# Capsule routing on gathered rows: the first remainders move from GpSimd to VectorE, by blocks, through a PSUM bank

### What is the reference?

```python
u = (lut[seq] @ s_w + s_b)              # 512 users x 200 items, 4 capsules x 128
for _ in range(3):
    c = softmax(where(mask == 0, -10000, capsule_b), axis=1)
    v = squash(einsum('bks,bksd->bkd', c, u))
    capsule_b = capsule_b + einsum('bksd,bkd->bks', u, v)
w = softmax(einsum('bd,bkd->bk', lut[seq[:, -1]], v))
score = einsum('bk,bkd->bd', w, v) @ emb_table.T     # 12500 items
```

### What was edited?

GpSimd's loop only issues gathers. For each block TensorE multiplies the upper halves of its rows by the bf16 identity into `logits_ps[1]`, one matmul of up to 512 columns (`spread_high`). VectorE subtracts this from the rows (`split_high`), and `split_low` follows. In the order the three stages stand together where `split_low` stood, for each of the ten blocks. A spread waits for the rows of its block and for the previous block's subtraction, as all use one bank.

```diff
-spread_factor:0.0 add_parts:0.0 masked_sum:0.0 split_low:1.0 scale:0.0 turn:1.0
...
+high:0.0 turn_copy_odd:0.4 mid:0.0 low:0.0 spread_bias:0.0 square:0.0 turn_back:0.0 log:0.0 one_plus:0.0 back_copy:0.0
+length:0.0 project:0.0 denominator:0.0 inverse:0.0 factor:0.0 spread_factor:0.0 add_parts:0.0 masked_sum:0.0
+spread_high:1.0 split_high:1.0 split_low:1.0 scale:0.0 turn:1.0 peak:0.0 shift:0.0 turn_copy_even:1.0 first:1.0
...
+        def high_ps(j):
+
+            return logits_ps[GROUPS - 1][:, 0:BLOCK_TILES[j] * D].rearrange("p (t d) -> p t d", d=D)
...
-            for n in range(GROUPS * TILES + ROWS_UNDER_WAY):
+            for n in range(GROUPS * TILES):
                 g, t = divmod(n, TILES)
                 before = n - ROWS_UNDER_WAY
                 if before >= 0:
                     pool.wait_ge(rows_landed[before % (ROWS_UNDER_WAY + 1)], 16 * (before // (ROWS_UNDER_WAY + 1) + 1))
...
-                if before >= 0:
-                    nc.gpsimd.tensor_tensor(exact[:, before, 1, :], exact[:, before, 0, :], high_half(exact[:, before, 0, :]),
-                                            ALU.subtract).then_inc(rest_ready, 1)
...
-                if stage == "split_low":
+                if stage == "split_high":
 
                     here = tiles_of(g, i)
-                    dve.wait_ge(rest_ready, tiles_to(g, i))
+                    dve.wait_ge(high_spread, g * BLOCKS + i + 1)
+                    nc.vector.tensor_tensor(exact[:, here, 1, :], exact[:, here, 0, :], high_ps(i), ALU.subtract).then_inc(rest_ready, 1)
+                elif stage == "split_low":
+
+                    here = tiles_of(g, i)
+                    dve.wait_ge(rest_ready, g * BLOCKS + i + 1)
...
-                if stage == "first":
+                if stage == "spread_high":
+
+                    wait_rows(pe, tiles_to(g, i))
+                    if g == i == 0:
+                        pe.wait_ge(ident16_ready, 1)
+                        pe.wait_ge(grams_copied, 4)
+                    else:
+                        pe.wait_ge(rest_ready, g * BLOCKS + i)
+                    mm(high_ps(i), ident16[:, :], high_half(exact[:, tiles_of(g, i), 0, :]), True, True).then_inc(high_spread, 1)
+                elif stage == "first":
```

More of the change, by code:

```diff
@@ L103 @@
 ORDER_TEXT = """
[L104 to L123, removed]
@@ L124 @@
-score:0.1 score_copy:0.0 total:1.1 invert:1.1 score:0.2 coefs:1.1 score_copy:0.1 coef_low:1.1 routes:1.1 shares:1.1
+newest:0.0 masked_first:0.0 newest_copy:0.0 share_bias:0.0 spread_high:0.0 split_high:0.0 split_low:0.0 turn:0.0
+turn_copy_even:0.0 first:0.0 turn_copy_odd:0.0 masked_first:1.0 share_bias:1.0 spread_high:0.1 split_high:0.1
+split_low:0.1 turn:0.1 turn_copy_even:0.1 first:0.1 turn_copy_odd:0.1 spread_high:0.2 split_high:0.2 split_low:0.2
+turn:0.2 turn_copy_even:0.2 first:0.2 turn_copy_odd:0.2 spread_high:0.3 split_high:0.3 split_low:0.3 first:0.3
@@ new lines @@
+turn:0.3 turn_copy_even:0.3 first:0.4 sum:0.0 capsules:0.0 spread_high:0.4 split_high:0.4 split_low:0.4 turn:0.4
+high:0.0 turn_copy_odd:0.4 mid:0.0 low:0.0 spread_bias:0.0 square:0.0 turn_back:0.0 log:0.0 one_plus:0.0 back_copy:0.0
+length:0.0 project:0.0 denominator:0.0 inverse:0.0 factor:0.0 spread_factor:0.0 add_parts:0.0 masked_sum:0.0
+spread_high:1.0 split_high:1.0 split_low:1.0 scale:0.0 turn:1.0 peak:0.0 shift:0.0 turn_copy_even:1.0 first:1.0
+exp:0.0 turn_copy_odd:1.0 total:0.0 invert:0.0 coefs:0.0 coef_low:0.0 routes:0.0 shares:0.0 share_bias:0.1 sum:0.1
@@ new lines @@
+spread_high:1.1 split_high:1.1 split_low:1.1 capsules:0.1 turn:1.1 high:0.1 mid:0.1 turn_copy_even:1.1 first:1.1
+turn_copy_odd:1.1 square:0.1 spread_bias:0.1 low:0.1 log:0.1 one_plus:0.1 turn_back:0.1 length:0.1 denominator:0.1
+back_copy:0.1 inverse:0.1 factor:0.1 project:0.1 spread_factor:0.1 masked_sum:0.1 spread_high:1.2 split_high:1.2
+split_low:1.2 add_parts:0.1 turn:1.2 scale:0.1 turn_copy_even:1.2 first:1.2 turn_copy_odd:1.2 accumulate:0.1
+spread_high:1.3 split_high:1.3 split_low:1.3 peak:0.1 first:1.3 shift:0.1 turn:1.3 exp:0.1 total:0.1
@@ new lines @@
+turn_copy_even:1.3 invert:0.1 first:1.4 coefs:0.1 sum:1.0 capsules:1.0 spread_high:1.4 split_high:1.4 split_low:1.4
+coef_low:0.1 turn:1.4 high:1.0 shares:0.1 mid:1.0 routes:0.1 low:1.0 square:1.0 turn_copy_odd:1.4 turn_back:1.0
+log:1.0 one_plus:1.0 sum:0.2 spread_bias:1.0 back_copy:1.0 length:1.0 project:1.0 denominator:1.0 inverse:1.0
+factor:1.0 spread_factor:1.0 add_parts:1.0 masked_sum:1.0 share_bias:0.2 scale:1.0 capsules:0.2 peak:1.0 shift:1.0
+exp:1.0 square:0.2 total:1.0 invert:1.0 log:0.2 coefs:1.0 length:0.2 coef_low:1.0 match:0.2 routes:1.0 shares:1.0
@@ new lines @@
+one_plus:0.2 denominator:0.2 inverse:0.2 factor:0.2 attend:0.2 share_bias:1.1 sum:1.1 capsules:1.1 match_sum:0.2
+high:1.1 mid:1.1 low:1.1 square:1.1 least:0.2 turn_back:1.1 spread_bias:1.1 log:1.1 one_plus:1.1 back_copy:1.1
+length:1.1 project:1.1 attention:0.2 denominator:1.1 inverse:1.1 factor:1.1 gain:0.2 spread_factor:1.1 add_parts:1.1
+masked_sum:1.1 final:0.2 scale:1.1 accumulate:1.1 final_copy:0.2 score:0.0 peak:1.1 shift:1.1 exp:1.1 score:0.1
+score_copy:0.0 total:1.1 invert:1.1 score:0.2 coefs:1.1 score_copy:0.1 coef_low:1.1 routes:1.1 shares:1.1
@@ L331, in capsule_routing @@
         rows_cleared = sem("rows_cleared")
-        rest_ready, low_ready = sem("rest_ready"), sem("low_ready")
+        high_spread, rest_ready, low_ready = sem("high_spread"), sem("rest_ready"), sem("low_ready")
         turn_ready = sem("turn_ready")
@@ L487, in _ @@
                     pool.wait_ge(rows_landed[before % (ROWS_UNDER_WAY + 1)], 16 * (before // (ROWS_UNDER_WAY + 1) + 1))
[L488 to L492, removed]
-                if before >= 0:
-                    nc.gpsimd.tensor_tensor(exact[:, before, 1, :], exact[:, before, 0, :], high_half(exact[:, before, 0, :]),
-                                            ALU.subtract).then_inc(rest_ready, 1)
+                nc.gpsimd.indirect_dma_start(
+                    out=exact[:, n, 0, :], out_offset=None, in_=table,
+                    in_offset=bass.IndirectOffsetOnAxis(ap=index[:, g, t:t + 1], axis=0), bounds_check=ITEMS - 1, oob_is_err=False
+                ).then_inc(rows_landed[n % (ROWS_UNDER_WAY + 1)], 16)
             with overflowed(pool):
```

### What does the profiler show before the change?

How to read it: one execution, slowest core, us unless ns; L and a number is a source line. 1 busy time by engine, 2 the same in 40 slices (tenths; PEclk the granted TensorE clock), 3 DMA queues, 4 the chain that set the end, 5 groups by cost and what they waited for, 6 DMA issues and landing times.

```text
span 122.4 us, 2613 instructions; the slowest of 8 cores (119.2 to 122.4 us)
## 1 busy us (share of the span) xinstructions
PE 72.7 (59%) x866; PEld 47.6 (39%) x866; DVE 42.9 (35%) x173; ACT 27.5 (23%) x86; POOL 52.4 (43%) x71
## 2 busy tenths in 40 slices
PE   0002997570405666555267968986787999399400
PEld 0001666440405525455046865955374263133000
DVE  2376400212112144362057256657456313312200
ACT  4042114100101203021014024314051237412200
POOL 6071788988889888898884000000000000000000
PEclk9999999755555555555555555555555599967985
DMA  0160011011110111101112999999810142524740
GB/s 9 26 201 5 16 48 31 16 31 31 38 27 18 30 29 34 36 18 37 30 31 42 298 260 281 284 300 301 295 71 0 45 180 87 219 72 159 217 92 8
DMA packets 6420, 12.09 MB, mean 99 GB/s; under 512 B 1265, under 2 KB 3057, under 8 KB 6402
## 3 DMA queue, kind: packets, MB, share of 16 engines
q1 hardware_dynamic: 5056, 9.65, 25.3%
q0 software_dynamic: 1056, 1.57, 5.1%
q10 hardware_dynamic: 290, 0.65, 1.9%
HBM read 9.23 MB, written 3.20 MB: 102 GB/s over the span
## 4 chain that ended last, share of the span: by engine, by line
PE 37%; issue 15%; POOL 13%; DVE 13%; DMA 7%; another core or an unknown queue 4%; ACT 3%; DVEq 1%; SPq 0%; POOLq 0%; ACTq 0%
POOL exact L489 10%; PE turned L927 10%; PE logits_ps L927 7%; PE sums_bank L927 7%; PE turned L995 6%; PE capsules_bank L927 6%; DMA exact<-in_table,index 4%; POOL exact L494 3%; DMA seq<-in_seq 2%; PE sums_bank L1034 1%; DVE exact L727 1%; DVE top L682 1%; DVE keys L684 1%; ACT outst L612 1%
## 5 line engine op out<-in xcount | busy, mean ns | idle before, releaser
L489 POOL DMA_INDIRECT exact<-in_table,index x32 | 34.4, 1075 | 8.0 <-issue 5.1
L995 PE MATMUL turned<-ident,exact 128*128 128x128 bf16 x96 | 11.9, 309 | 11.6 <-DVE exact L727 11.3
L927 PE MATMUL turned<-tableT_sb,final 128*32 128x448 f32 (+1 forms) x112 | 15.2, 678 | 1.6 <-ACT final L606 1.3
L995 PEld LDWEIGHTS turned<-ident,exact 128*128 128x128 bf16 x96 | 9.4, 141 | 16.0 <-issue 15.8
L494 POOL TENSOR_TENSOR exact<-exact 128x128 f32<-128x128 f32 x32 | 13.1, 412 | 1.2 <-DMA exact<-in_table,index 0.5
L727 DVE TENSOR_TENSOR exact<-exact 128x512 f32<-128x512 f32 (+1 forms) x10 | 5.9, 592 | 19.1 <-POOL exact L494 19.1
L555 ACT COPY partsT<-turned 128x384 f32<-128x384 f32 x8 | 3.8, 478 | 28.8 <-PE turned L995 28.3
L927 PE MATMUL capsules_bank<-w_gram,sums 128*32 128x256 f32 (+1 forms) x48 | 5.8, 538 | 5.2 <-DVE sums L740 3.6
L612 ACT COPY outst<-turned 128x448 f32<-128x448 f32 (+1 forms) x11 | 5.8, 529 | 9.6 <-PE turned L927 9.6
L927 PEld LDWEIGHTS turned<-tableT_sb,final 128*32 128x32 f32 x112 | 4.1, 125 | 9.6 <-issue 9.4
L735 DVE COPY partsT<-turned 128x384 f32<-128x384 f32 x8 | 4.5, 557 | 9.3 <-PE turned L995 9.3
(11 more groups left out here) (125 smaller groups left out, 104.3 us busy)
## 6 DMA issues: line engine op xcount, KB each, us to landing
tableT_sb<-in_tableT SPq DMA_DIRECT2D x20, 312.5 KB, 8.8
scores<-outst SPq DMA_DIRECT2D x12, 224.0 KB, 3.3
exact<-in_table,index POOLq DMA_INDIRECT x32
scores<-outst SPq DMA_DIRECT2D x2, 218.5 KB, 4.3
params<-in_params ACTq DMA_DIRECT2D x1, 322.0 KB
consts<-in_consts ACTq DMA_DIRECT2D x1, 306.0 KB, 3.7
seq<-in_seq SPq DMA_DIRECT2D x2, 25.0 KB, 2.5
row_params<-in_row_params ACTq DMA_DIRECT2D x1, 2.5 KB
```

What stands on the lines that cost most here:

```text
L489: nc.gpsimd.indirect_dma_start(out=exact[:, n, 0, :], out_offset=None, in_=table, in_offset=bass.IndirectOffsetOnAxis(ap=index[:, g, t:t + ...
L927: return nc.tensor.matmul(out_, lhsT, rhs, start=start, stop=stop, skip_group_check=True)
L995: last = nc.tensor.transpose(dst[:, j * P:(j + 1) * P], part(g * TILES + pair * PAIR + j // X_PARTS, j % X_PARTS), ident16[:, :])
```

### How fast was the old version?

| what | before |
|---|---|
| measured, median of 3 (lowest to highest) | 122.78 us (122.53 to 122.94) |
| profiled execution, span | 122.4 us (cores 119.2 to 122.4) |
| PE, DVE, ACT, POOL busy | 72.7, 42.9, 27.5, 52.4 us |
| gathers on GpSimd, L489 | 32, 34.4 us, mean 1075 ns |
| first remainders on GpSimd, L494 | 32, 13.1 us, mean 412 ns |
| second remainders on VectorE, L727 | 10, 5.9 us, mean 592 ns |
| granted TensorE clock, 30 to 94 us | 0.50 of full speed |

### What did the forecast say?

Bound by GpSimd's gathers and first remainders up to 40 us, then by the chain through TensorE and VectorE. 122.8 - 4.5 + 3.4 = 121.7 us, lowered to 121.4 for work hidden in waits; range 118.9 to 123.5.

### What happened to the run time?

Run time went up by 26.8%.

| what | before | after |
|---|---|---|
| measured, median | 122.66 us (122.23 to 122.94, 4 runs) | 155.57 us (155.29 to 155.76, 4 runs) |
| ratio after to before | | 1.268 (95% interval 1.262 to 1.273) |
| profiled execution, span | 122.4 us | 153.9 us |
| spans of cores 0 to 3 | 119.2 to 122.4 us | 122.5 to 124.0 us |
| spans of cores 4 to 7 | 119.7 to 120.8 us | 152.2 to 153.9 us |

The kernel became 27% slower, where 121.4 us was forecast. There are two losses: four cores are 30 us behind the other four, and those other four are themselves slower than before. The distance between the dies is no accident of one execution: in all four, cores 4 to 7 took 152.2 to 154.1 us and cores 0 to 3 took 122.2 to 124.0 us.

The account below looks back on a forecast made before the run.

Parts of the forecast that it names:

- the faster gather stream: GpSimd without its subtraction: each gather takes 1.38 us (mean 1.08 plus gap 0.30) instead of 1.68, with three under way.
- The strongest way to the other side: The 5.4 us stall before a sum recurs or grows, or added engine handovers cost 5 us, not 3.4: 123.9 us.
- Group 0 starts earlier: Gather 15 starts near 32.8 us instead of 36.35; first sums' last matmuls run at about 37, not 41.71: 4.5 us off.
- What the spreads give back: Spreads and VectorE subtractions in the chain, at blocks 0.4, 1.0, 1.3 and 1.4, plus 0.2 on TensorE: 3.4 us added.
- The table load isn't on the path: The table's load starts some 8 us earlier, but scores wait for the final vector rather than for it; no gain counted.

### Why was the prediction wrong?

**The main cause: the shorter gaps between gathers.** The prediction took the faster gather stream for pure gain, "1.38 us, which three under way just allow". With GpSimd's subtraction gone the gathers start 1.34 us apart on average instead of 1.64, and while they run TensorE's completions (the semaphore updates that report a finished matmul) reach the other engines up to 22.8 us late on one of the two dies of four cores: a matmul that ends at 29.2 us raises its semaphore at 51.0. All four cores of that die end at 152.2 to 153.9 us against 122.5 to 124.0 on the other. With an unused subtraction put back behind each gather, and nothing else, the ratio to the kernel before fell from 1.268 to 1.078 (131.4 us); with only two gathers under way, and no arithmetic on GpSimd, it was 1.072 (130.6 us); with all the new matmuls taken out and the pace kept the kernel took 146.3 us, with completions up to 31.8 us late. So the pace of the gathers sets off the stall, which needs neither the new matmuls nor the lack of arithmetic on GpSimd. It is a matter of odds and not of a sharp limit: with gathers 1.29 to 1.42 us apart in 12 of 12 executions some core fell 20 us or more behind the other die, at 1.60 to 1.75 us in 3 of 28.

**The sign was in the trace before, and was named as a risk of 5 us.** The strongest way to the other side was a stall, released by something that the profile doesn't name, that "recurs or grows", at 123.9 us. It was this mechanism: on core 2 before, the completion of the sums' matmuls was 3.7 us late. But the prediction tied its growth to the earlier load of the table. No completion is late after 59.4 us on core 7, where that load runs at some 300 GB/s; it is the gathers. And it was sized by its old length, where the new pace made it 30 us.

**Group 0 starts earlier: right in its direction, a little too large.** The last gather of group 0 was to start near 32.8 us and to land by 36.7, the first sums were to be ready 4.5 us earlier. On core 0, of the die that isn't held up (an undisturbed core), that gather started at 31.84 us and had landed by 34.4. The copy of group 0's first sums moved from 42.59 to 38.80 us, 3.8 us; on the other three undisturbed cores it came at 39.6 to 40.4, so 2.2 us at the least. The row of the kernel before (core 5) and that of after (core 0), from ScalarE's timeline:

```profile
42.59 0.19 ACT L563 COPY sums<-sums_bank 128x32 f32<-128x32 f32 x1 [0.27 <-PE sums_bank L927]
...
69.68 0.19 ACT L563 COPY sums<-sums_bank 128x32 f32<-128x32 f32 x1 [0.27 <-PE sums_bank L927]
```

```profile
38.80 0.19 ACT L566 COPY sums<-sums_bank 128x32 f32<-128x32 f32 x1 [0.27 <-PE sums_bank L935]
...
73.87 0.19 ACT L566 COPY sums<-sums_bank 128x32 f32<-128x32 f32 x1 [0.27 <-PE sums_bank L935]
```

Little of it comes from the faster gathers. With the unused subtraction on GpSimd, and so gathers 1.61 us apart, the same copy came at 39.7 to 41.1 us on the undisturbed cores; with the fast gathers and no spreads (the new matmuls that put the upper halves into PSUM) it came at 36.1 to 36.9. So in the changed kernel the spreads hold group 0 back by some 3 us, and the rows no longer do.

**What the spreads give back: mis-sized, 3.4 us forecast, 8.0 measured.** The second rows are group 1's first sums. From group 0's to group 1's the kernel took 69.68 - 42.59 = 27.1 us before and 73.87 - 38.80 = 35.1 after. The prediction let the added work stand in the chain only at four of the blocks and hide in waits elsewhere. But TensorE's order has the turn (the transposes of a block) right behind the spread, so TensorE waits there for both subtractions, and group 0's steps wait behind it. The turns ahead of which it waits in this stretch on core 0, and the only such one on core 5 of the kernel before:

```profile
41.84 0.80 PE L1012 MATMUL turned<-ident,exact 128*128 128x128 bf16 x6 [1.31 <-DVE exact L735]
...
50.86 1.44 PE L1012 MATMUL turned<-ident,exact 128*128 128x128 bf16 x12 [1.85 <-DVE exact L735]
...
59.59 1.44 PE L1012 MATMUL turned<-ident,exact 128*128 128x128 bf16 x12 [0.83 <-DVE exact L735]
...
68.23 1.01 PE L1012 MATMUL turned<-ident,exact 128*128 128x128 bf16 x8 [1.84 <-DVE exact L735]
```

```profile
51.04 1.44 PE L995 MATMUL turned<-ident,exact 128*128 128x128 bf16 x12 [0.26 <-DVE exact L727]
```

They are blocks 0.4, 1.0, 1.1 and 1.2 (group and block): 5.8 us of waits instead of 0.3, and the five spreads of the stretch take 2.6 us on TensorE, together about the 8.0. The forecast had nothing for blocks 1.1 and 1.2, and 0.2 us for TensorE's own work. With the same subtractions on VectorE but no spread matmul the undisturbed cores took 111.0 us (median) against 123.7; with group 1's spreads one block earlier, 116.7, and the way from sums to sums fell from 35.1 to 70.44 - 40.25 = 30.2 us. VectorE's own work cost little: without the spread matmuls the way from group 0's first sums to group 1's was 64.32 - 36.27 = 28.1 us, against 27.1 before.

**The table load isn't on the path: wrong on some cores, to the change's favour.** On undisturbed core 5 before, the scores waited 2.0 us for the table:

```profile
PE turned L927 <- DMA tableT_sb<-in_tableT: 2.0, 1, 2.0
```

From group 1's first sums to the end that core took 119.9 - 69.68 = 50.2 us; core 0 after took 122.5 - 73.87 = 48.6. The account of an undisturbed core is thus -3.8 + 8.0 - 1.6 = +2.6 us, from 119.9 to 122.5: even without the stall the change was no gain. The die without the stall took 122.2 to 124.0 us in the four executions, at and over the top of the forecast range of 123.5.

**Still open.** These runs don't show which resource the gathers fill. Of the completions that can be paired it reaches TensorE's alone. It took all four cores of one die in each execution with fast gathers, but only two cores of one (144.6 and 148.3 us) in a stalled execution of the kernel before, and the last late completion comes some 3 us behind the start of the last gather (59.4 and 56.0 us). The updates missing from the trace go with it: they are missing on the held-up die in every trace of these kernels, the one before included. So the recording itself may take part, or even be what is held up first; that wasn't tested, as all timed executions here carry per-core spans and clocks. That the pace sets the stall off is shown; why it does, and why on one die, isn't. The Trainium skill, page "SBUF — State Buffer", section "Who interferes with whom", states that a DMA never contends with a compute engine. During the table load this trace agrees, with no late completion. During the gathers TensorE's completions are up to 22.8 us late; that isn't shown to be contention in SBUF, as it can arise anywhere on the way from matmul to semaphore, but the rule can't be read as a promise that gathers cost TensorE no time.

### What carries over to other kernels?

An unexplained wait in the chain, "remote" or "unknown", is a cost with a cause: before the work around it is made denser, find out what it goes with, here by comparing the two dies and by looking at each semaphore's update beside the end of the instruction that raises it. A pause in a stream of gathers can be worth more than the time it takes, at least in recorded executions like all of these, and the way to see that is to put back only the pause. And when a step is moved to another engine by way of a third, put the first step well ahead of its user in that engine's order: a sequence of spread, two subtractions and turn cost some 7 us more than the same instructions one block apart.

### What did the runs show of the hardware that was not expected?

- TensorE's completions were held up by up to 23 us, and by up to 31.8 us without the new matmuls, while GpSimd issued indirect gathers of 128 rows 1.29 to 1.42 us apart on all eight cores. It was on one die only, which was die 1 with the changed kernel and die 0 in the later runs, on two chips. VectorE's and ScalarE's completions, as far as they can be paired, were not late.
- There is no sharp limit between the paces: 12 of 12 executions stalled at the fast pace, 3 of 28 at 1.60 to 1.75 us, one of them of the kernel before.
- On the disturbed die the traces have 100 to 136 of a core's 528 increments by gathers at the fast pace and 282 to 357 at the slow one; on the other die 518 or more. The Trainium skill, page "DMA: Bandwidth & Descriptors", section "Why a DMA increments its semaphore by 16 and not by 1", states that all 16 engines post an increment for a DMA issued by GpSimd; on the undisturbed cores the trace agrees, with 518 to 528 of 33 x 16 = 528.
- A gather lands 2.5 to 2.6 us from its start on undisturbed core 0 in most cases, where the prediction had read 3.9 us from when a later gather could start.
- The granted clock hardly mattered: on one die without spreads the cores had 0.717 and 0.970 and both took 111.0 us.
